# Two half-size buffers in two stages of a fused layer, and one cast moved from ScalarE to VectorE

**Profile.** One profiled execution on the slowest core, in us unless ns is written; L12 is line 12 of the kernel. 1 busy time (PEld: TensorE's weight loads), 2 busy tenths in 40 slices (PEclk: granted clock), 3 DMA queues, 4 the chain that ended last, 5 costly groups with the idle time before them and its releaser, 6 DMA issues.

```text
span 7678.5 us, 48563 instructions; the slowest of 8 cores (7646.5 to 7678.5 us)
## 1 busy us (share of the span) xinstructions
PE 3483.6 (45%) x16291; PEld 1498.5 (20%) x16291; DVE 1785.3 (23%) x2295; ACT 1411.0 (18%) x2171; POOL 160.9 (2%) x310
## 2 busy tenths in 40 slices
PE   0000000023666118999999997011105525365253
PEld 0000000011221003444444443000002212122121
DVE  0100111124443441111111110664461111111211
ACT  0014777743111322000000001011100000000000
POOL 1000000000000000000000000000000000000000
PEclk9999999985666557999999998555558868678686
DMA  9998333321111110212121212112233333333333
GB/s 110 118 129 155 115 115 111 115 77 61 55 55 57 53 55 25 64 53 64 53 64 53 63 54 69 58 30 88 88 97 91 89 109 103 93 112 100 107 102 94
DMA packets 354481, 632.92 MB, mean 82 GB/s; under 512 B 40314, under 2 KB 270270, under 8 KB 329662
## 3 DMA queue, kind: packets, MB, share of 16 engines
q1 hardware_dynamic: 312448, 520.73, 21.2%
q0 software_dynamic: 41792, 109.08, 11.5%
HBM read 638.05 MB, written 167.77 MB: 105 GB/s over the span
## 4 chain that ended last, share of the span: by engine, by line
PE 40%; DVE 16%; ACT 12%; DMA 12%; issue 7%; another core or an unknown queue 6%; SPq 4%; POOL 1%; DVEq 1%; ACTq 0%; POOLq 0%
PE pd L1024 12%; PE pu L852 12%; PE pg L859 12%; DMA wdsl<-wdnT 5%; DMA ep<-x_dram 3%; ACT zbf L212 3%; ACT zbf L209 3%; DVE vq L941 3%; DVE btmp L939 3%; PE pz L589 2%; SPq L952 1%; SPq L909 1%; DVE vq L943 1%; POOL wdsl L1009 1%
## 5 line engine op out<-in xcount | busy, mean ns | idle before, releaser
L1024 PE MATMUL pd<-wdsl,v2sl 128*128 128x512 bf16 x4096 | 917.3, 388 | 937.5 <-DMA wdsl<-wdnT 543.9
L852 PE MATMUL pu<-uT_s,wslab 128*128 128x512 bf16 x4096 | 906.8, 380 | 0.8 <-ACT uT_s L801 0.8
L859 PE MATMUL pg<-uT_s,gslab 128*128 128x512 bf16 x4096 | 904.9, 379 | 0.0
L1024 PEld LDWEIGHTS pd<-wdsl,v2sl 128*128 128x128 bf16 x4096 | 406.8, 100 | 1449.1 <-issue 987.4
L421 PE MATMUL pp<-w4b,H 128*128 128x4 bf16 x1792 | 63.4, 166 | 1245.5 <-ACT H L412 1245.5
L874 DVE SCALAR_TENSOR_TENSOR vtmp<-pu,wsupT,silb 128x1024 f32<-128x1024 f32 x128 | 164.3, 1284 | 1551.5 <-ACT silb L868 1551.5
L852 PEld LDWEIGHTS pu<-uT_s,wslab 128*128 128x128 bf16 x4096 | 401.1, 98 | 485.8 <-issue 3.8
L859 PEld LDWEIGHTS pg<-uT_s,gslab 128*128 128x128 bf16 x4096 | 400.8, 98 | 483.3
L1032 DVE TENSOR_TENSOR acc<-acc,pd 128x512 f32<-128x512 f32 x256 | 176.2, 688 | 1337.6 <-PE pd L1024 1337.6
L919 PE MATMUL pq<-vq,h_s 128*128 128x512 bf16 x256 | 136.9, 584 | 686.0 <-DMA vq<-v_dram 644.2
L868 ACT ACTIVATE silb<-pg,wsgT 128x1024 f32<-128x1024 f32 x128 | 142.6, 1114 | 1611.6 <-PE pg L859 1611.6
(11 more groups left out here) (136 smaller groups left out, 1998.9 us busy)
## 6 DMA issues: line engine op xcount, KB each, us to landing
v2sl<-v_dram SPq DMA_DIRECT2D x256, 512.0 KB, 16.6
G<-xfull SPq DMA_DIRECT2D x112, 1024.0 KB, 5.0
wup_bf<-wupT POOLq DMA_DIRECT2D x16, 2048.0 KB, 164.3
wgate_bf<-wgateT POOLq DMA_DIRECT2D x16, 2048.0 KB, 478.8
G<-xown SPq DMA_DIRECT2D x32, 1024.0 KB, 6.4
wslab<-wup_bf SPq DMA_DIRECT2D x512, 64.0 KB, 2.0
gslab<-wgate_bf SPq DMA_DIRECT2D x512, 64.0 KB, 2.0
v_dram<-vchB SPq DMA_DIRECT2D x64, 512.0 KB, 2.7
```

Source lines behind the costliest of these rows:

```text
L852: last = pe.matmul(pu[par][:, s * 512:(s + 1) * 512], wslab[w % 2][:, c * 256 + jj * 128: c * 256 + (jj + 1) * 128], uT_s[:, c * T + hh * ...
L859: last = pe.matmul(pg[par][:, s * 512:(s + 1) * 512], gslab[w % 2][:, c * 256 + jj * 128: c * 256 + (jj + 1) * 128], uT_s[:, c * T + hh * ...
L1024: last = pe.matmul(pd[par][:, :], v2sl[:, jj * T + tch * 128: jj * T + (tch + 1) * 128], wdsl[:, jj * 512:(jj + 1) * 512], start=(jj == 0) ...
```

**Timings so far.**

| stage | from, to (us) | PE | DVE | ACT | clock | DMA share |
|---|---|---|---|---|---|---|
| pass over previous rows | 650, 1610 | 57.72 | 125.97 | 687.66 | 1.00 | 0.38 |
| own rows: scan, first transform | 1610, 2855 | 542.32 | 523.92 | 323.72 | 0.61 | 0.15 |
| up and gate projections | 2855, 4725 | 1812.33 | 282.36 | 196.81 | 0.97 | 0.18 |
| second transform | 4725, 5721 | 141.17 | 526.21 | 138.66 | 0.50 | 0.22 |
| down projection | 5721, 7678 | 923.44 | 294.02 | 0.00 | 0.74 | 0.39 |

**Reference program.**

```python
x = x + _L0_attn_ref(_layernorm(x), W, lam_logit, eta, gamma, beta)
x = x + _L0_ffn_ref(_layernorm(x), SU_ug, SU_dp, Wscale_ug, Wscale_dp, W_up, W_gate, W_down)
...
    # attention: lam = sigmoid(lam_logit), 4 of them
    z = jnp.einsum('btd,ed->bte', x, W)
    m = _gated_scan(lam, z)            # m_t = lam * m_{t-1} + z_t
    h = z + jnp.einsum('btdk,k->btd', m, eta)
    # then a layer norm of h with gamma and beta
...
    # feed-forward: HIDDEN 2048, INTER 8192, SCALE 64
    x = fwht(x * SU_ug) / SCALE
    x_up = x @ W_up.T * (Wscale_ug[:INTER] * SCALE)
    x_gate = x @ W_gate.T * (Wscale_ug[INTER:] * SCALE)
    x = jax.nn.silu(x_gate) * x_up
    x = fwht(x * SU_dp) / SCALE        # over 8192 values
    x = x @ W_down.T * (Wscale_dp * SCALE)
```

**Modification.** The cast to `H` becomes a VectorE instruction, with the waits that follow from it. The second transform goes through eight parts of 256 columns with two buffers `vq2`. The down projection goes through eight groups of 8 row blocks in each block of columns, with two buffers each for `v2sl` and `wdsl`. `SYVQ`, `SYV2`, `SYSL2` and `GPD2` become pairs of semaphores.

```diff
@@ -376,7 +378,7 @@
         for jp in range(PREV):
             b = jp % 2
             if jp >= 2:
-                SY.wait(AC, m_prep_ac[jp - 2])
+                SY.wait(DV, m_prep_ac[jp - 2])
             SY.wait(DV, m_dvc)
             m_ld = SYG[b].emit(lambda sy, jp=jp, b=b: sy.dma_start(
                 out=G[b][:, :], in_=xfull[jp * 128:(jp + 1) * 128, :]))
@@ -385,12 +387,10 @@
             AC.wait(SYG[b], m_ld)
             if jp >= 2:
                 AC.wait(DV, m_prep_dv[jp - 2])
-                AC.wait(AC, m_prep_ac[jp - 2])
+                AC.wait(DV, m_prep_ac[jp - 2])
             mvar, mrs = emit_stats(lambda b=b: G[b][:, :], lambda: zbf[:, :], sp,
                                    extra_dv_wait=(DV, m_coefs) if jp == 0 else None)
             DV.wait(AC, mrs)
-            if jp >= 1:
-                DV.wait(AC, m_prep_ac[jp - 1])
             DV.emit(lambda dv, jp=jp: dv.tensor_scalar(
                 w4f[:, :], lnlam_b[:, :], expo_s[:, jp:jp + 1], None, ALU.mult))
             DV.wait(DV, DV.n)
@@ -406,14 +406,13 @@
             mw4 = DV.emit(lambda dv, jp=jp, b=b: dv.tensor_scalar(
                 w4b[b][:, :], w4f[:, :], pmask_s[:, jp:jp + 1], None, ALU.mult))
             m_prep_dv.append(mw4)
-            AC.wait(DV, mw4)
+            DV.wait(DV, mw4)
             if jp >= 2:
-                AC.wait(PE, m_prep_pe[jp - 2])
-            mcast = AC.emit(lambda ac, b=b, sp=sp: ac.activation(
-                Hh[b][:, :], G[b][:, :], AF.Identity, bias=statc[:, sp + 1:sp + 2]))
+                DV.wait(PE, m_prep_pe[jp - 2])
+            mcast = DV.emit(lambda dv, b=b, sp=sp: dv.tensor_scalar(
+                Hh[b][:, :], G[b][:, :], statc[:, sp + 1:sp + 2], None, ALU.add))
             m_prep_ac.append(mcast)
-            PE.wait(AC, mcast)
-            PE.wait(DV, mw4)
+            PE.wait(DV, mcast)
 
             def pmm(pe, jp=jp, b=b):
                 last = None
...
@@ -489,6 +488,7 @@
         for j in range(TC):
             b = j % 2
             SY.wait(AC, m_prep_end_ac)
+            SY.wait(DV, m_prep_end_dv)
             if j >= 2:
                 SY.wait(AC, m_a0_ac[j - 2])
             m_ld = SYG[b].emit(lambda sy, j=j, b=b: sy.dma_start(
...
@@ -894,47 +894,51 @@
         _close_stack(stB1)
         stB2 = contextlib.ExitStack()
         _open_stacks.append(stB2)
-        vq = stB2.enter_context(nc.sbuf_tensor("vq", [128, JC * 512], BF16))
-        btmp2 = stB2.enter_context(nc.sbuf_tensor("btmp2", [128, 32 * 512], BF16))
+        vq2 = [stB2.enter_context(nc.sbuf_tensor(f"vq{i}", [128, JC * 256], BF16))
+               for i in range(2)]
+        btmp2 = stB2.enter_context(nc.sbuf_tensor("btmp2", [128, 32 * 256], BF16))
         pq = [stB2.enter_context(nc.psum_tensor(f"pq{i}", [128, 512], F32)) for i in range(2)]
 
         m_v2st = {}
-        for q in range(4):
-            if q == 0:
+        m_bf_end = {}
+        prev_evq = [0, 0]
+        for e in range(8):
+            p = e % 2
+            if e == 0:
                 SY.wait(SYV[0], SYV[0].n)
                 SY.wait(SYV[1], SYV[1].n)
-            if q >= 1:
-                SY.wait(SYV2, m_v2st[q - 1])
+            if e >= 2:
+                SY.wait(SYV2[p], m_v2st[e - 2])
             for c in range(JC):
-                SYVQ.emit(lambda sy, q=q, c=c: sy.dma_start(
-                    out=vq[:, c * 512:(c + 1) * 512],
-                    in_=v_dram[c * 128:(c + 1) * 128, q * 512:(q + 1) * 512]))
-            mldq = SYVQ.n
-            prev_evq = [0, 0]
-            mmq_last = None
+                SYVQ[p].emit(lambda sy, e=e, c=c, p=p: sy.dma_start(
+                    out=vq2[p][:, c * 256:(c + 1) * 256],
+                    in_=v_dram[c * 128:(c + 1) * 128, e * 256:(e + 1) * 256]))
+            mldq = SYVQ[p].n
             for c in range(JC):
                 par = c % 2
-                PE.wait(SYVQ, mldq)
+                PE.wait(SYVQ[p], mldq)
                 PE.wait(AC, prev_evq[par])
-                mmq = PE.emit(lambda pe, c=c, par=par: pe.matmul(
-                    pq[par][:, :], h128_s[:, :], vq[:, c * 512:(c + 1) * 512],
+                if e >= 2:
+                    PE.wait(DV, m_bf_end[e - 2])
+                mmq = PE.emit(lambda pe, c=c, par=par, p=p: pe.matmul(
+                    pq[par][:, 0:256], h128_s[:, :], vq2[p][:, c * 256:(c + 1) * 256],
                     start=True, stop=True))
                 AC.wait(PE, mmq)
-                mevq = AC.emit(lambda ac, c=c, par=par: ac.copy(
-                    vq[:, c * 512:(c + 1) * 512], pq[par][:, :]))
+                mevq = AC.emit(lambda ac, c=c, par=par, p=p: ac.copy(
+                    vq2[p][:, c * 256:(c + 1) * 256], pq[par][:, 0:256]))
                 prev_evq[par] = mevq
             m_h128q = AC.n
             DV.wait(AC, m_h128q)
             prev = DV.n
             for dist in (1, 2, 4, 8, 16, 32):
-                blkw = dist * 512
+                blkw = dist * 256
                 ngrp = JC // (2 * dist)
 
-                def bfq(dv, dist=dist, blkw=blkw, ngrp=ngrp, which=0):
...
+            m_bf_end[e] = prev
             SY.wait(DV, prev)
             for c in range(JC):
-                SYV2.emit(lambda sy, q=q, c=c: sy.dma_start(
-                    out=v2_dram[c * 128:(c + 1) * 128, q * 512:(q + 1) * 512],
-                    in_=vq[:, c * 512:(c + 1) * 512]))
-            m_v2st[q] = SYV2.n
-        m_b2_end_sy = SYV2.n
+                SYV2[p].emit(lambda sy, e=e, c=c, p=p: sy.dma_start(
+                    out=v2_dram[c * 128:(c + 1) * 128, e * 256:(e + 1) * 256],
+                    in_=vq2[p][:, c * 256:(c + 1) * 256]))
+            m_v2st[e] = SYV2[p].n
+        m_b2_end_sy = (SYV2[0].n, SYV2[1].n)
         m_b2_end_pe = PE.n
         m_b2_end_dv = DV.n
 
...
-        v2sl = stB3.enter_context(nc.sbuf_tensor("v2sl", [128, 16 * T], BF16))
-        wdsl = stB3.enter_context(nc.sbuf_tensor("wdsl", [128, 16 * 512], BF16))
+        v2sl = [stB3.enter_context(nc.sbuf_tensor(f"v2sl{i}", [128, 8 * T], BF16))
+                for i in range(2)]
+        wdsl = [stB3.enter_context(nc.sbuf_tensor(f"wdsl{i}", [128, 8 * 512], BF16))
+                for i in range(2)]
...
         for ihq in range(4):
             m_accz = DV.emit(lambda dv: dv.memset(acc[:, :], 0.0))
-            m_add = {}
-            for g in range(4):
-                SY.wait(SYV2, m_b2_end_sy)
-                if not (ihq == 0 and g == 0):
-                    SY.wait(PE, m_g_pe)
-                for jj in range(16):
-                    SYSL.emit(lambda sy, g=g, jj=jj: sy.dma_start(
-                        out=v2sl[:, jj * T:(jj + 1) * T],
-                        in_=v2_dram[(g * 16 + jj) * 128:(g * 16 + jj + 1) * 128, :]))
-                mv2 = SYSL.n
-                if not (ihq == 0 and g == 0):
-                    GP.wait(PE, m_g_pe)
-                else:
+            for sg in range(8):
+                sp_ = (ihq * 8 + sg) % 2
+                if first:
+                    SY.wait(SYV2[0], m_b2_end_sy[0])
+                    SY.wait(SYV2[1], m_b2_end_sy[1])
                     GP.wait(PE, m_b2_end_pe)
                     GP.wait(DV, m_b2_end_dv)
-                    GP.wait(SYV2, m_b2_end_sy)
-                for jj in range(16):
-                    GPD.emit(lambda gp, g=g, ihq=ihq, jj=jj: gp.dma_start(
-                        out=wdsl[:, jj * 512:(jj + 1) * 512],
-                        in_=wdnT[(g * 16 + jj) * 128:(g * 16 + jj + 1) * 128,
-                                 ihq * 512:(ihq + 1) * 512]))
-                mwd = GPD.n
+                    GP.wait(SYV2[0], m_b2_end_sy[0])
+                    GP.wait(SYV2[1], m_b2_end_sy[1])
+                    first = False
+                else:
+                    SY.wait(PE, m_sg_pe.get(sp_, 0))
+                    GP.wait(PE, m_sg_pe.get(sp_, 0))
+                for jj in range(8):
+                    jcg = sg * 8 + jj
+                    SYSL2[sp_].emit(lambda sy, jcg=jcg, jj=jj, sp_=sp_: sy.dma_start(
+                        out=v2sl[sp_][:, jj * T:(jj + 1) * T],
+                        in_=v2_dram[jcg * 128:(jcg + 1) * 128, :]))
+                mv2 = SYSL2[sp_].n
+                for jj in range(8):
+                    jcg = sg * 8 + jj
+                    GPD2[sp_].emit(lambda gp, jcg=jcg, jj=jj, ihq=ihq, sp_=sp_: gp.dma_start(
+                        out=wdsl[sp_][:, jj * 512:(jj + 1) * 512],
+                        in_=wdnT[jcg * 128:(jcg + 1) * 128, ihq * 512:(ihq + 1) * 512]))
+                mwd = GPD2[sp_].n
                 for tch in range(TC):
                     par = tch % 4
-                    PE.wait(SYSL, mv2)
-                    PE.wait(GPD, mwd)
+                    PE.wait(SYSL2[sp_], mv2)
+                    PE.wait(GPD2[sp_], mwd)
                     PE.wait(DV, m_padd.get(par, 0))
                     PE.wait(DV, m_accz)
 
-                    def dmm(pe, g=g, tch=tch, par=par):
```

(70 more changed lines are left out.)

**Effect.** The kernel now needs 5.4% less time.

The kernel became faster: the ratio is 0.9455, with a 95% interval of 0.9372 to 0.9538. The median of all 14 executions is 7385.06 us (7255.79 to 7855.83), that of 12 of the kernel before 7975.51 us (7678.82 to 8100.04); the best times are 7255.79 and 7678.82 us. Its span is 7229.4 us at a clock of 0.798, against 7678.5 us at 0.798 for core 3 before.

The account below looks back on a forecast made before the run. Bounds: ScalarE, then the 1 MB load, in previous rows; transfer issue in the Hadamard stage; slab loads stalling TensorE in the down projection. From 7680: -245 + 300 - 525 gives 7210, put at 7220 us, 7050 to 7420 in 8 of 10.

Parts of the forecast that it names:

- the down projection: Down projection: two half slabs in turn hide a load of about 22 us behind 28.5 us of matmuls; -525 us.
- the pass over previous rows: Pass over previous rows: the cast leaves ScalarE, steps wait for their load, 7.0 us instead of 9.2; -245 us.
- the second transform: Hadamard stage: no prefetch, eight parts add 240 us of transfers and about 60 of matmul and copy pairs; +300 us.
- The three terms: Whole kernel: -245 us in previous rows, +300 in the Hadamard stage, -525 in the down projection; sum -470 from 7680.
- Twelve inner loads: Down projection: load waits inside the blocks, 44 us each with the tail, would go; 530 us.
- shrinks a little: Down projection: epilogues stay at 110 us each, and the load behind each gets a little shorter; no size given.
- the pair of matmul and copy: Hadamard stage: doubled pairs at some 0.5 us instead of 0.70 add about 60 us.
- the count of 110 steps: Pass over previous rows: 110 steps each save 2.2 us; 245 us removed.
- The strongest way to the other side: Transfers and matmuls no faster together; down projection and previous rows gain nothing, finer Hadamard stage shows: 7980 us; slower 0.02.

**Why the prediction came out as it did.**

The forecast was 7220 us, 460 us below the profiled 7680, with the gain in the down projection, a smaller gain in the pass over previous rows, and a loss in the second transform. Measured were 7255.79 us at best (7678.82 before) and 449 us less on core 3. Every term had its sign, and the order of sizes held; all three sizes were off by 8 to 15%, and the near total is partly luck: a gain 50 us larger than forecast stands against a loss 44 us larger and a gain 19 us smaller. The three terms lead to 7210 us; the 10 us up to 7220 had no reason given.

**Main cause.** The change is faster because in the down projection a second buffer lets TensorE multiply while the next group loads. TensorE's waits for loads there fell from 937.5 to 373.5 us and the stage from 1961 to 1386 us. With this part of the change alone the kernel took 7150.94 us (ratio 0.9287), more gain than the whole change brings (0.9455). With the changed kernel's half-size groups kept in a single buffer it took 7926.58 us, 671 us more than the changed kernel: not the size of the groups gains, but the overlap.

**The down projection was put at -525 and measured -575.** The mechanism, inner loads that vanish and epilogues that stay, was right. The failed step is the sum behind it. Twelve inner loads were put at 44 us each (530 us) and measured 42.4 (509 us). What came on top was counted only as "shrinks a little", and 525 is even less than the 530 us of the loads alone. It was 66 us:

- 34 us: the three waits across an epilogue went from 131 to 120 us, with a load of half the size behind each.
- 20 us: the first matmul of the stage started 26 instead of 46 us after its first load was issued.
- 25 us: the 4096 matmuls took 892.1 instead of 917.3 us. Before, sixteen pieces started after a wait, at a granted clock of 0.50 (the first 3 us of the piece that began at 5865 us) and 1.00 soon after (from 5872 us on); in the changed kernel only four do. With a single buffer the first 49 matmuls of a piece took 1.9 us more than the next 49; an estimate of 12 x 1.9 = 23 us follows for the twelve restarts that went. The forecast put this at nothing.
- 14 us back: from the last matmul to the end it took 109 instead of 95 us. No run here shows why.

**The second transform was put at +300 and measured +344.** That two buffers prefetch nothing when the next loads stand behind this part's stores in the one queue was right, and it was right to price a half-size transfer like a whole one, 0.47 us: loads and stores added 233 of the 240 us forecast. With the loads merely moved ahead of the stores, at the same sizes and number of transfers, the stage took 743 instead of 1328 us and the kernel 6733.65 us. With two row blocks in each transfer, in pieces of the same 512 B, loads or stores of a part took 17 instead of 30 us and the kernel 7050.78 us. The failed step is the pair of matmul and copy, "at some 0.5 us instead of 0.70, about 60 more". Its own figures give 512 x 0.5 - 256 x 0.70 = 77 us, so the sum was wrong. The pairs of a part took 31.7 us in the first two parts and 35.2 us in the other six, 0.50 and 0.55 us each, against 45.5 us before: 2 x 31.7 + 6 x 35.2 - 4 x 45.5 = 93 us. The copies took 0.34 us in the first two parts and 0.37 us after them; the cause of that stays open. The butterflies, put at nothing, added 8 x 68.6 - 4 x 132.6 = 18 us: VectorE was busy some 11 us longer (534.9 against 523.5), and there are 72 more pauses of 0.1 us between its instructions.

**The pass over previous rows was put at -245 and measured -226.** The step of 7.0 us instead of 9.2, bound by the load that is issued when the cast frees its buffer, came out. The failed step is the count of 110 steps. Only 12 of the 112 steps (13 after) were done by 700 us, and the first nine came 37 us apart (38 after), as they waited for `G`: from 340 to 700 us ScalarE waited 234.1 us for `xfull` before and 269.9 after, and the DMA share was 1.00 both times. From 340 to 640 us GpSimd's queue, which casts the up and gate weights, took 87% of the DMA engines' time. A shorter step gains next to nothing there; 99 steps gained 2.2 us each. The own rows then lost 6 us. Their first load now waits for VectorE: it was issued at 1427.76 us, right behind the last of VectorE's copies that follow the pass (1427.00 us), where it was ahead of them before (1620.00 us).

**The strongest way to the other side did not come about**: transfers and matmuls do run together. The load of the next group fits behind 27.9 us of matmuls (223.33 / 8): with a single buffer a load was waited for 21.1 us.

**What to carry to other kernels.**

A second buffer gains only what the issuing queue lets through: read, in the order of the program, whether the loads of the next part stand ahead of the wait for this one's result (585 us of the stage here, 530 us of the kernel). Before cutting a part in two, count transfers and not only bytes: with no gap in the issuing engine's track and the DMA engines half busy, a transfer of 64 KB took 0.47 us to issue like one of 128 KB. That does not hold at every size: the 512 KB loads `v2sl<-v_dram` took 0.90 us each (16 in 14.34 us). When a step gets shorter, count the steps that it bounds; those that wait for a shared resource are to be left out of the product.

**What the runs showed of the hardware.**

- SyncE issued a transfer of 128 rows in 0.47 us, with 64 KB and with 128 KB in it (64 in 30.12 and in 30.89 us). One of 256 rows of 512 B took 0.51 to 0.57 us (32 in 16.25 to 18.32 us), with the DMA engines at 8 to 9 tenths.
- With a single buffer, after a load wait of some 20 us, the first 49 matmuls of 512 columns took 12.65 us and the next 49 took 10.74 us; the granted clock was 0.50 in the first 3 us and 1.00 from 8 us on. Over a block of columns, waits included, the granted clock was 0.82 with the pauses and 0.99 without.
- Matmuls and the transfers into the other buffer did not slow each other measurably: 222.8 us for 1024 matmuls at a DMA share of 0.64 is 0.218 us each, against 0.219 (10.74 us for 49) with a single buffer, where no load runs beside the matmuls.
